# Expert pages in the same part as attention, three lists of pages, results laid out by partition

**Profile.** How to read it: one execution, slowest core, us unless ns; L and a number is a source line. 1 busy time by engine, 2 the same in 40 slices (tenths; PEclk the granted TensorE clock), 3 DMA queues, 4 the chain that set the end, 5 groups by cost and what they waited for, 6 DMA issues and landing times. The chain is left out here.

```text
span 415.2 us, 12493 instructions
## 1 busy us (share of the span) xinstructions
PE 329.5 (79%) x4847; PEld 254.9 (61%) x4847; DVE 243.6 (59%) x635; ACT 196.8 (47%) x342; POOL 136.3 (33%) x238
## 2 busy tenths in 40 slices
PE   1568999998898998988999998472799608997920
PEld 0346767776566776666777775341689608897920
DVE  8777878788768878867878978711315401111105
ACT  6524754445876446776544675211286302443410
POOL 2561222224111661131462211540043752443430
PEclk9999999999999999999999999866699968999975
DMA  7900569695000000000010000000555415565419
GB/s 204 384 24 2 104 129 183 148 168 105 8 3 2 29 29 2 3 2 2 22 35 4 2 2 4 26 27 16 152 173 171 134 51 163 167 178 162 142 47 257
DMA packets 41118, 35.95 MB, mean 87 GB/s; under 512 B 3667, under 2 KB 33366, under 8 KB 40802
## 3 DMA queue, kind: packets, MB, share of 16 engines
q1 hardware_dynamic: 36530, 29.82, 27.7%
q0 software_dynamic: 2272, 4.24, 3.0%
q10 hardware_dynamic: 2256, 1.05, 1.0%
HBM read 21.23 MB, written 14.32 MB: 86 GB/s over the span
## 5 line engine op out<-in xcount | busy, mean ns | idle before, releaser
L619 POOL TENSOR_SCALAR_AFFINE_SELECT a_sb<-a_sb 128x256 f32<-128x256 f32 x128 | 50.2, 422 | 165.9 <-ACT a_sb L696 165.9
L1030 DVE SCALAR_TENSOR_TENSOR qv<-ring,bi,pow_all 128x256 f32<-128x256 f32 (+3 forms) x160 | 74.2, 530 | 15.7 <-PE ring L767 15.6
L696 ACT ACTIVATE a_sb<-sc 128x768 f32<-128x768 f32 x64 | 50.7, 806 | 38.4 <-PE sc L852 38.4
L1276 POOL DMA_INDIRECT back_hbm<-ys,xs x39 | 38.5, 986 | 72.6 <-ACT ys L1295 70.1
L1395 DVE COPY xt_page<-pe_x 128x128 f32<-128x128 f32 x39 | 11.3, 291 | 83.3 <-PE pe_x L1328 83.3
L687 ACT ACTIVATE gate<-ring,bi 128x512 f32<-128x512 f32 x32 | 22.0, 688 | 73.1 <-DVE og L1011 42.7
L1289 ACT ACTIVATE ht<-pe_h 128x512 f32<-128x512 f32 x39 | 23.2, 596 | 69.3 <-PE pe_y L1349 57.4
L765 PE MATMUL ring<-xn_hi,wi_hi 128*128 128x512 f32 x96 | 44.6, 464 | 9.4 <-ACT gate L687 5.6
L1337 PE MATMUL pe_h<-xt_page,w_page 128*128 128x128 f32 x312 | 43.9, 287 | 2.7 <-issue 2.7
L1349 PE MATMUL pe_y<-w,ht 128*128 x312 | 42.8, 281 | 0.7 <-ACT ys L1295 0.6
L1337 PEld LDWEIGHTS pe_h<-xt_page,w_page 128*128 128x128 f32 x312 | 40.5, 203 | 2.9 <-issue 2.9
(11 more groups left out here) (173 smaller groups left out, 536.9 us busy)
## 6 DMA issues: line engine op xcount, KB each, us to landing
w_page<-in_w SPq DMA_DIRECT2D x39, 256.0 KB, 2.9
rows_hbm<-blank SPq DMA_DIRECT2D x8, 1040.0 KB, 7.9
xs<-rows_hbm SPq DMA_DIRECT2D x39, 65.0 KB, 2.3
w<-in_w SPq DMA_DIRECT2D x2, 1024.0 KB, 8.9
x_all<-in_x SPq DMA_DIRECT2D x4, 256.0 KB, 6.6
a_sb<-in_w_in SPq DMA_DIRECT2D x4, 256.0 KB, 4.2
v_sb<-in_w_in SPq DMA_DIRECT2D x4, 256.0 KB, 6.5
back<-back_hbm SPq DMA_DIRECT2D x4, 256.0 KB, 5.8
```

The costliest lines, as they stand in the source:

```text
L619: last = nc.gpsimd.affine_select(out=diag, in_=diag, compare_op=ALU.is_ge, fill=0.0, base=0, pattern=[[0, 2], [1, P]], channel_multiplier=-1)
L696: nc.scalar.activation(a_sb[:, n % 2, b, :, :], sc[:, b, :, 0:3 * P], ACT.Copy).then_inc(a_copied, 1)
L1030: return nc.vector.scalar_tensor_tensor(out=dst, in0=src, scalar=bias, in1=table, op0=ALU.add, op1=ALU.mult)
L1276: nc.gpsimd.indirect_dma_start(s.back_hbm[:, :], bass.IndirectOffsetOnAxis(xs[:].bitcast(I32)[:, j % NX, D + 1:ROW], 0), ys[:, j % NY, :], ...
```

**Starting point.**

| | us |
|---|---|
| time, median of 3 (lowest to highest) | 416.56 (414.66 to 417.52) |
| time of the profiled execution | 417.04 |
| its span | 415.2 |
| PE busy | 329.5 (79%) |
| DVE busy | 243.6 (59%) |
| ACT busy | 196.8 (47%) |
| POOL busy | 136.3 (33%) |

**Task.**

```python
# L0_attn_ref on layernorm(x), after a layer norm of its own
h = alpha * h + k[:, :, :, None] * v[:, :, None, :]        # per step of 256 tokens, 8 sequences
o = einsum('bhi,bhij->bhj', q, h)
y = (o * silu(gate)).reshape(B, S, 1024) @ WO.T + bO
x = x + (residual + y)
# L0_ffn_ref on layernorm(x)
logits = einsum('btd,ed->bte', x, Wr)                       # 8 experts
topk_vals, topk_idx = top_k(softmax(logits), 2)
gate = one_hot(topk_idx) weighted by topk_vals / topk_vals.sum(-1)
hid = silu(einsum('btd,efd->btef', x, W1))                  # 128 -> 512
out = einsum('bte,bted->btd', gate, einsum('btef,edf->bted', hid, W2))
x = x + out
```

**Patch.** One function, `network`, takes the place of `attention` and `experts`. The pages follow the last step of attention in the same block; they use attention's PSUM tiles (`sc` for both products, the ring for turned rows), and the last two output products of attention stand between the first pages. There are three lists of pages (0 to 8, 9 to 16, 17 to 38): the first of groups 0 and 1, made at step 25; the second with group 2; the third with group 3. SyncE loads one register per page (the first row), and takes the expert from it by a division by a heap's size, a constant. The eight sends of group 2's rows stand after step 31, those of group 3 after page 7. The buffers are 12 pages of rows, 8 of results, 6 of W1 (before 10, 4, 4). The results of a token and its place are numbered by partition, so that a partition's part of a piece is one stretch of 2 KB, in 8 pieces; the output is stored in 8 pieces.

```diff
-        s.EARLY = (2 * (T - GT) - E * (P - 1) + P - 1) // P
-        s.LATE = (2 * T + E * (P - 1)) // P - s.EARLY
+        full = [(2 * g * GT - E * (P - 1) + P - 1) // P for g in (G - 2, G - 1)]
+        s.PAGES = (2 * T + E * (P - 1)) // P
+        s.FIRST = [0, full[0], full[1], s.PAGES]
...
+        results = s.back_hbm.rearrange("(p t k) d -> p t k d", k=2, p=P)
...
+            for j in range(J):
+                if j in s.FIRST:
+                    i = s.FIRST.index(j)
+                    sp.wait_ge(s.pages_ready, i + 1)
+                    for g in ((0, 1), (2,), (3,))[i]:
+                        sp.wait_ge(s.sent_out[g], 16 * 2 * TG)
+                if j >= NX:
+                    sp.wait_ge(*sent(j - NX))
+                row = sp.value_load(s.page_of[0:1, j:j + 1], min_val=0, max_val=s.BLANK)
+                sp.dma_start(xs[:, j % NX, :], s.rows_hbm[bass.ds(row, P), :]).then_inc(x_in[j % NX], 16)
+                if j >= NW:
+                    sp.wait_ge(h_full, j - NW + 1)
+                w = w1.rearrange("p (e f) -> p e f", f=DFF)[:, bass.ds(row // s.HEAP, 1), :]
+                sp.dma_start(w1_page[:, j % NW, :], w.rearrange("p a f -> p (a f)")).then_inc(w1_in[j % NW], 16)
...
+            for i in range(2 * TG):
+                send_rows(nc, pool, s, G - 2, *divmod(i, TG))
+            for j in range(J):
+                pool.wait_ge(y_scaled, j + 1)
+                nc.gpsimd.indirect_dma_start(...)
+                if j == 7:
+                    for i in range(2 * TG):
+                        send_rows(nc, pool, s, LAST, *divmod(i, TG))
...
+                turn_in(0)
+                turn_in(1)
+                outs(N - 1)
+                pe.wait_ge(a_copied, 2 * N)
+                pe.wait_ge(s.w2_in, 2 * 16)
+                first(0)
                 project_out(N - 2)
-                outs(N - 1)
-                project_out(N - 1)
+                for i in range(J):
+                    if i + 2 < J:
+                        turn_in(i + 2)
+                    if i + 1 < J:
+                        first(i + 1)
+                    if i == 0:
+                        project_out(N - 1)
+                    second(i)
+                    if i == 0:
+                        turn_y(LAST)
+                    if i == 3:
+                        turn_u(LAST)
+                    if i == 4:
+                        logits(LAST)
+                    if i == 7:
+                        counts(LAST)
...
             def gated(n):
+                if n:
+                    dve.wait_ge(og_ready, n)
...
-                        if g == G - 1:
-                            full_pages(nc, s, chain)
...
+                    if p == 1 and g == LAST:
+                        count_pages(nc, s, chain, 0)
+                        list_pages(nc, s, chain, 0)
+                turned_in(0)
+                turned_in(1)
                 og_lower(N - 2)
                 gated(N - 1)
                 og_lower(N - 1)
+                for i in range(J):
+                    if i + 2 < J:
+                        turned_in(i + 2)
+                    if i == 0:
+                        add_y(LAST)
+                        norm_rows(nc, s, LAST, chain)
+                    if i == 1:
+                        finish_norm(nc, dve, s, LAST, chain)
+                    if i == 2:
+                        count_pages(nc, s, chain, 0)
+                    if i == 3:
+                        list_pages(nc, s, chain, 1)
+                    if i == 5:
+                        choose_first(nc, dve, s, LAST, filled(dve, "logits", LAST), chain)
+                    if i == 6:
+                        choose_second(nc, s, chain)
+                    if i == 7:
+                        give_places(nc, dve, s, LAST, filled(dve, "counts", LAST), chain)
+                    if i == 8:
+                        count_pages(nc, s, chain, P - 1)
+                    if i == 9:
+                        list_pages(nc, s, chain, 2)
```

More of the change, by code:

```diff
@@ L87, in build @@
         s.T, s.NT, s.G, s.TG = T, NT, G, TG
-        s.PAGES = E * NT + 1
-        s.rows_hbm = nc.dram_tensor("rows_hbm", [s.PAGES * P, ROW], F32, kind="Internal").ap()
+        s.HEAP = 2 * T
+        s.BLANK = (E - 1) * s.HEAP + T
+        s.rows_hbm = nc.dram_tensor("rows_hbm", [E * s.HEAP, ROW], F32, kind="Internal").ap()
         s.back_hbm = nc.dram_tensor("back_hbm", [2 * T, D], F32, kind="Internal").ap()
-        s.EARLY = (2 * (T - GT) - E * (P - 1) + P - 1) // P
-        s.LATE = (2 * T + E * (P - 1)) // P - s.EARLY
+        full = [(2 * g * GT - E * (P - 1) + P - 1) // P for g in (G - 2, G - 1)]
+        s.PAGES = (2 * T + E * (P - 1)) // P
+        s.FIRST = [0, full[0], full[1], s.PAGES]
+        s.LONGEST = max(b - a for a, b in zip(s.FIRST, s.FIRST[1:]))
         s.x_all = sb("x_all", [P, NT, D])
@@ L118, in build @@
         s.page_ends = sb("page_ends", [P, NT])
-        s.page_no = sb("page_no", [P, s.LATE])
+        s.page_no = sb("page_no", [P, s.LONGEST])
         s.upto = sb("upto", [P, E, E])
@@ L146, in build @@
         s.skip = sb("skip", [P, E])
[L147 to L152, removed]
+        s.past = sb("past", [P, s.LONGEST, E])
+        s.past_skip = sb("past_skip", [P, s.LONGEST, E])
+        s.expert_f = sb("expert_f", [P, s.LONGEST])
+        s.page_f = sb("page_f", [P, s.LONGEST])
+        s.expert_of = sb("expert_of", [P, s.PAGES], I32)
+        s.page_of = sb("page_of", [P, s.PAGES], I32)
         s.ident_ready = sem("ident_ready")
@@ L174, in build @@
         s.row_ready = [sem(f"row_ready{k}") for k in range(2)]
-        attention(nc, sb, sem, s, x, w_in, w_out, b_in, b_v, cols, alpha, alpha_row, w2, w_router, NT, G, TG, NB)
-        experts(nc, sb, sem, s, w1, out)
+        network(nc, sb, sem, s, x, w_in, w_out, b_in, b_v, cols, alpha, alpha_row, w1, w2, w_router, out,
+                NT, G, TG, NB)
 def blank_row(nc, pool, s):
@@ L197, in routing_tables @@
     nc.gpsimd.iota(c[:, 0:E], pattern=[[-1, E]], base=E, channel_multiplier=0)
-    nc.gpsimd.iota(c[:, 8:8 + E], pattern=[[s.T, E]], base=0, channel_multiplier=0)
+    nc.gpsimd.iota(c[:, 8:8 + E], pattern=[[s.HEAP, E]], base=0, channel_multiplier=0)
     nc.gpsimd.iota(c[:, 16:16 + NT], pattern=[[P, NT]], base=P, channel_multiplier=0)
-    nc.gpsimd.iota(c[:, 32:32 + s.LATE], pattern=[[1, s.LATE]], base=0, channel_multiplier=0)
-    nc.gpsimd.iota(s.bound[:], pattern=[[s.T, 2], [P, NT]], base=0, channel_multiplier=1).then_inc(s.table_step, 1)
+    nc.gpsimd.iota(c[:, 32:32 + s.LONGEST], pattern=[[1, s.LONGEST]], base=0, channel_multiplier=0)
+    nc.gpsimd.iota(s.bound[:], pattern=[[1, 2], [2, NT]], base=0, channel_multiplier=2 * NT).then_inc(s.table_step, 1)
     pool.wait_ge(s.table_step, 3)
@@ L211, in routing_tables @@
     nc.gpsimd.tensor_copy(s.page_ends[:], c[:, 16:16 + NT])
-    nc.gpsimd.tensor_copy(s.page_no[:], c[:, 32:32 + s.LATE]).then_inc(s.tables_ready, 1)
+    nc.gpsimd.tensor_copy(s.page_no[:], c[:, 32:32 + s.LONGEST]).then_inc(s.tables_ready, 1)
 def silu_next(nc, s, ready, i):
@@ L274, in route, with largest, wide, choose_first @@
     return mm
-def choose(nc, dve, s, g, bank, chain):
-    TG = s.TG
+def largest(nc, s, src, k, chain):
+    def wide(v):
+        return v.unsqueeze(2).to_broadcast([P, s.TG, E])
+    chain(nc.vector.tensor_reduce(s.most[:, k, :], src, AX.X, ALU.max))
+    chain(nc.vector.tensor_tensor(s.cand[:], src, wide(s.most[:, k, :]), ALU.is_equal))
+    chain(nc.vector.tensor_tensor(s.cand[:], s.cand[:], s.rank[:].unsqueeze(1).to_broadcast([P, s.TG, E]), ALU.mult))
+    chain(nc.vector.tensor_reduce(s.red[:], s.cand[:], AX.X, ALU.max))
+    chain(nc.vector.tensor_tensor(s.hot[:, k, :, :], s.cand[:], wide(s.red[:]), ALU.is_equal))
+def choose_first(nc, dve, s, g, bank, chain):
     if g == 0:
         dve.wait_ge(s.tables_ready, 1)
-    nc.vector.tensor_copy(s.logits[:].rearrange("p t e -> p (t e)"), bank[:, 0:TG * E]).then_inc(s.lg_read, 1)
+    nc.vector.tensor_copy(s.logits[:].rearrange("p t e -> p (t e)"), bank[:, 0:s.TG * E]).then_inc(s.lg_read, 1)
     dve.wait_ge(s.lg_read, g + 1)
[L283 to L298, removed]
+    largest(nc, s, s.logits[:], 0, chain)
+def choose_second(nc, s, chain):
+    TG = s.TG
+    chain(nc.vector.scalar_tensor_tensor(out=s.rest[:], in0=s.hot[:, 0, :, :], scalar=NEG, in1=s.logits[:],
                                          op0=ALU.mult, op1=ALU.add))
-    largest(s.rest[:], 1)
+    largest(nc, s, s.rest[:], 1, chain)
     nc.vector.tensor_tensor(s.mix[:, 0:TG, :], s.hot[:, 0, :, :], s.hot[:, 1, :, :], ALU.add).then_inc(s.hot_ready, 1)
@@ L348, in send_rows @@
     if g == 0:
-        pool.wait_ge(s.blanked, 16 * ((s.PAGES + 15) // 16))
+        pool.wait_ge(s.blanked, 16 * (E + 1))
     pool.wait_ge(s.place_ready, g + 1)
@@ L352, in send_rows, with count_pages @@
                                  s.rows[:, k, t, :], None).then_inc(s.sent_out[g], 16)
-def held_pages(nc, s, chain, extra):
```

(200 more changed lines are left out.)

210 lines of the change are left out of this document (removed).

**After the run.** New time over old: 0.9276, so faster.

| | us |
|---|---|
| before, median of 4 (lowest to highest) | 417.04 (414.66 to 418.62) |
| after, median of 4 | 386.89 (385.33 to 387.58) |
| ratio, 95% interval | 0.9276, 0.9223 to 0.933 |
| profiled execution, span | 386.75, 385.0 |

What follows compares the result with a forecast made beforehand. The prediction took a serial path from attention's last output through group 3's routing and the late pages to the read back as the bound: 416.6 - 11 (start) - 12 (page stretch) - 2 (tail) = 391.6, so 392 us, range 384 to 403.

Steps and rivals of the forecast that it cites:

- one serial path: Kernel's end: attention's last output, start of the pages, group 3's routing, 22 late pages, read back; three things on it go.
- The start: First page's product on PE, at about 282 instead of 292.9, in the wait for the output gate: 11 us less.
- The release of the late pages: Group 3 routed some 10 us sooner after its output; its rows land near 320 instead of 339.5, about when page 17 is due.
- The pace: Page stretch: with one register load SyncE falls from 2.19 us a page below PE's 2.0; 39 x 2.0 = 78 us.
- the whole page stretch: First product to start of read back less its 3.5 us drain: 93 us instead of 105, so 12 less.
- The price named for the routing between pages: Page stretch: 8 us for group 3's and attention's last products, 7 for routing holds and a lower clock at first.
- The feared case: 17 early pages wait for routing or sends, 4 us each instead of 2: adds 34, ends at 426; slower by over 1%: 0.02.
- The tail: From 401.6 to 415.2, DMA bound in short pieces; longer ones give about 2 us back.

**Why the prediction was right.**

It said 392 us, in a range of 384 to 403, faster by 24.6 us; the kernel takes 386.89, faster by 30.

**The main cause.** The prediction called the end of the kernel one serial path: attention's last products, the early expert pages, the release of the last 22 pages by group 3's routing, and those pages at SyncE's pace. That holds. The change took three waits of similar size from it, each shown by putting it back alone in the changed kernel: the pages held until attention's last output is copied cost 10.7 us; group 3's routing steps and sends at their old, later pages cost 7.2 us; a second register load per page on SyncE costs 7.2 us. With these three and the old buffers put back together the kernel takes 416.08 us, 0.995 of the kernel before, so they are nearly the whole of the 30 us. Each of these costs is uncertain by about 3 us, and the buffers put back alone cost nothing measurable.

**The start (forecast 11 us).** The prediction had the first page's product at about 282 instead of 292.9, in the wait for the output gate. The place was right: the rows of the first pages were already in SBUF and turned, and the product fills that wait. But it came at 277.5, 15.4 us earlier, because the wait itself came sooner. Attention's last head products, which it follows, ended at 277.6 where they had ended at 280.7: they no longer stand behind step 30's output product and its own wait of 2.19 us for the gate, and they took 1.5 us instead of 2.7, at a higher granted clock (0.83 against 0.67 over 270 to 280 us). Holding the pages behind attention puts the product at 289.3 and costs 10.7 us of time; the rest up to 292.9 belongs to the other parts. The change of block is among them: SyncE issued the first page's rows 3.5 us after attention's output was copied in the kernel before, and 1.0 us after it with the pages held in the one block. It was not undone by itself.

**The release of the late pages (forecast: rows land near 320, when page 17 is due).** They landed at 318.0. PE still waited: page 16's product started 4.6 us after page 15's, where 1.9 is the rule, against 12.8 before. The date was right, but not its reason as stated: group 3 was to be routed "some 10 us sooner after its output". From the copy of attention's last output to the landing of the last rows it took 55.7 us before and 36.1 after, 19.6 less; with 10 less the rows would have landed near 328. What I had not seen is how the start and the release hang together: with the pages held, the last send moved by 10.9 us and page 16 by 10.9. The routing steps stand between the pages in each engine's order, so an earlier first page is an earlier release. An earlier release by packing the steps comes on top: with the steps back at their old pages the last send moved by 6.7 us and the time by 7.2.

**The pace.** The prediction gave PE's 2.0 us a page once SyncE loads one register. Measured: SyncE 1.66, PE 1.90 by its own rows, 1.97 from page 16 to 38, where it was 2.30. The term was in the sum but lumped with the release in 12 us for the whole page stretch, which gained 15.0 (from 105.1 to 90.1): 8.2 in the wait for the late rows, 7.3 in the late pages' pace, about 1.3 at the end, less 2.0 in the early pages. Buffers had no part in it that can be measured: with 10, 4 and 4 the pace is 1.94 and the time the same.

**The price named for the routing between pages.** Extra work and holds were put at 15 us (8 and 7) beside 78 for 39 pages, a stretch of 93 us. From the first product at 277.5 to 3.5 us before the read back at 371.1 it is 90.1: 74 for 39 pages at 1.90, and 16 for the rest. So the 3 us too much lay in the pace of 2.0, not in the holds. The early pages 0 to 15 took 38.8 us, 2.0 more than before, with attention's last two output products now among them. The feared case, 4 us for each early page, didn't come: they took 2.6.

**The tail (forecast 2 us).** This step failed: "the tail is DMA bound in short pieces; longer ones give about 2 back". The time gave nothing back: 17.1 us before, 17.2 after, and with rows of 512 bytes and the old pieces put back the kernel takes 386.18 us. The step was wrong in what follows the DMA. The read back did get shorter by 1.6 us, 9.4 before and 7.8 after from its first issue to its last landing, but VectorE's adds, cut finer, ended 3.3 us after that landing instead of 1.4, so they took what the DMA gave. (This is read from the traces; no run changed the adds alone.) The Trainium skill, "DMA: Bandwidth & Descriptors", section Specifications, gives 512 B as the least transfer for line rate; the rows read back were 512 bytes already, and by that rule a 2 KB piece would gain nothing. These traces do not agree for the read back itself: in the last 2 us before the first store is issued it moved 317 GB/s in rows of 512 bytes (304 with them put back) and 353 in stretches of 2 KB.

So the direction and the mechanisms of the start, the release and the pace held. The time came 4.7 us under the forecast sum of 391.6: the start was sized 4.4 us too small and the page stretch 3.0, the tail 2 too large, and the kernel before measured 417.0 where the sum began at 416.6.

**What to carry to other kernels.**

Where work B follows work A and B's first inputs are known early, put B's first steps into A's last waits in the same instruction streams; if steps that release B's later work are strung between B's first steps, each us won at the start is won at the release too (here 10.9 us at both). When a DMA queue is issued per step, compare its own time per step with that of the engine it feeds: here 2.26 against 1.90 us made a step of 2.39, and taking out one register load made it 1.97. Before you cut a last transfer into other pieces, look at what runs behind its landing: here the adds took back the 1.6 us that the transfer gave. Undo the parts of a change one at a time and then together: the sum of single costs against the joint one tells whether they overlap.

**What the runs showed of the hardware that was not expected.**

- A second register load on SyncE cost about 0.6 us per page against a division of the first (issues of a page's rows 2.26 us apart with two loads, 1.66 with one), a third of PE's 1.90 us for a page.
- Reading 2 MB of results back was faster in stretches of 2 KB than in rows of 512 bytes: 7.8 us against 8.5 (and 9.4 in the kernel before), at 353 GB/s against 304 (317) in the last 2 us before the first store. The end did not come sooner (17.2 us from the last product, against 16.9 and 17.1): VectorE's adds, cut finer, ended 3.3 us after the last landing, against 2.1 and 1.4.
- Eight indirect sends in a row on GpSimd took 10.2 us (1.27 each); with four result buffers ScalarE stood 4.97 us for a scatter behind them, and the kernel was no slower, because PE was waiting for the rows of those same sends.
